# The first group of a head's scores in four column tiles of 32 keys

## The chip, the cores and the metric

The kernel runs on all eight cores of one Trainium2 chip. Each core runs the same program on its own 256 of the 2048 queries and on all keys, in an order of its own; the cores exchange nothing. The metric is the device time of the slowest core in microseconds, as the median of several executions.

## The reference

One transformer layer over x of 2048 tokens by 512 channels, in float32, cut here to what matters:

```python
xn = layernorm(x)                                   # no weight, no bias
q, k, v = rope(xn @ Wq.T), rope(xn @ Wk.T), xn @ Wv.T     # 32 heads of 16 channels
gate = q @ mean of k over chunks of 64 keys         # future chunks out, own chunk always in
allowed = chunk among the 4 largest gates, and key not later than the query
p = softmax(where(allowed, q @ k.T / 4, -1e30))
o = p @ v
o = o * rsqrt(mean(o * o) + 1e-6) * o_norm_weight * sigmoid(xn @ Wg1.T @ Wg2.T)
y = x + o @ Wo.T + routed expert(xn)                # one of 8 low-rank experts per token
```

## The kernel before, in words

The program has three stretches: projections and key sums (to about 145 us), the experts beside the first maxima (to about 160 us), then a loop over the 32 heads (to about 307 us) and a short end with the output projection. The change lies in the loop.

A head's operands stand on the partitions of two stacks: `kstack` (rows of keys, a ring of four heads, filled by DMA from DRAM through SP's queue) and `qstack` (rows of queries and of the mask that says which chunks are allowed and what maximum to subtract). Both are bf16 and 128 rows deep.

TensorE does four things for a head, each in a function of its own:

- `piece(h, n)`, L797, five for a head: scores with the queries as weights, to find the row maxima two heads ahead. Each is four matmuls with 32 columns of weights (32 queries), in the column tiles at 0, 32, 64 and 96, each with 512 moving columns (L810), and up to four small ones of 64 columns that add the causal mask (L815). They write one of two PSUM banks in turn, which VectorE reads with a maximum (L1498). A piece waits until VectorE has read the piece two before it.
- `max_rows(h)`, L775: transposes of mask and maxima (L784), which ScalarE copies into `qstack` (L1193).
- `scores(h, g)`, L818, three groups for a head: the scores again, now with 128 keys as weights and up to 256 queries as moving columns. Groups have the key tiles 1 to 4, then 5, 0, 9, 6, 7, 10, then 8 and 11 to 15. Tiles 0 and 1 get a second matmul of 128 columns that adds the causal mask of the query's own chunk (L834). Tiles 1 to 4 have 256 queries each. The group's last matmul raises `s2_done`, on which ScalarE takes the exponential of the group (L1218) out of one of two pairs of PSUM banks.
- `values(h, g)`, L837: probabilities times values, float32, with 17 columns of weights for a key tile, in one of the four column tiles by `QUAD` (L844). Each is two instructions.

After some heads `merge` (L787, matmuls at L793, 32 columns of weights in four column tiles) brings four heads together, and before some `gates` (L748, 128 columns of weights) computes chunk gates.

Weights of 128 columns (`scores`, `gates`) use the whole array; `piece`, `max_rows`, `values` and `merge` use column tiles.

The order on TensorE is written out by hand in the loop at L1014. For head h it is: scores(h, 0), piece(h+2, 0), values(h-1, 1), piece(h+2, 1), values(h-1, 2), gates (for some h), scores(h, 1), scores(h, 2), piece(h+2, 2), max_rows(h+1), piece(h+2, 3), values(h, 0), piece(h+2, 4), merge (for some h). After head 29 there are no pieces left. scores(h, 0) waits on a semaphore of ScalarE (L826) until max_rows(h) has been copied, and until the exponential of two groups before is done. ScalarE's own order in a head (L1244): exponential 0, the copy of the outputs of the head before (L1226), exponential 1, the copy of max_rows(h+1) (L1193), exponential 2. VectorE's (L1563): maxima of pieces 0 and 1, the choice of chunks for later heads, maxima of pieces 2, 3 and 4.

Of the kernel before, what the change touches and what calls it, by code (L numbers as in the profile page):

```python
# [9 lines left out]
P = 128  # L10
# [21 lines left out]
RING = 4  # L32
# [29 lines left out]
def q_range(j):  # L62

    if j == 0:
        return 0, 128
    if j < 6:
        return 0, 256
    if j < 9:
        return 0, 192
    if j < 13:  # L70
        return 0, 128
    return 64, 128
# [64 lines left out]
def wait(eng, sem, value):  # L137
    if value > 0:
        eng.wait_ge(sem, value)
# [45 lines left out]
def misc_at(what, i):  # L185
    return MISC_USES.index((what, i))
# [13 lines left out]
def build(nc, x, xt, xq, wqkv, wlr, wg2, wo, wa, wb, onorm, br, rope, ropeq, krows, cbias, fut, perm, identf, identb, tri,  # L200
# [8 lines left out]
    with ExitStack() as ctx:  # L209
        def sb(name, shape, dt):  # L210
            return ctx.enter_context(nc.sbuf_tensor(name, shape, dt))
# [26 lines left out]
        idb = sb("idb", [P, P], BF16)  # L238
        tri_sb = sb("tri_sb", [P, CH], BF16)
        own_sb = sb("own_sb", [P, 2, P], BF16)  # L240
# [6 lines left out]
        kstack = sb("kstack", [P, RING, S], BF16)  # L247
        qstack = sb("qstack", [P, NH, NQ], BF16)
# [86 lines left out]
        wide = late[:, 3 * KT * NQ:3 * KT * NQ + QT * D].rearrange("p (t n) -> p t n", t=QT)  # L335
# [117 lines left out]
        def s2_pair(i):  # L453

            b = 2 + 2 * (i % 2)
            return ps[:, b:b + 2, :].rearrange("p b c -> p (b c)")
# [176 lines left out]
        def _(pe):  # L633
# [184 lines left out]
            def scores(h, g):  # L818

                i = NG * h + g  # L820
                wait(pe, exp_done, i - 1)
                if i == 1:

                    pe.wait_ge(e_read, QT)
                if g == 0:
                    pe.wait_ge(misc_read, misc_at("max", h) + 1)  # L826
                dst = s2_pair(i)
                for j in PV_ORDER[g]:
                    at, (q0, q1) = TILE_AT[j][1], q_range(j)
                    mm = pe.matmul(dst[:, at:at + q1 - q0], kstack[:, h % RING, j * P:(j + 1) * P], qstack[:, h, q0:q1],  # L830
                                   start=True, stop=(j > 1))
                    if j <= 1:

                        mm = pe.matmul(dst[:, at + P * j:at + P * j + P], idb[:], own_sb[:, j, :], start=False, stop=True)  # L834
                mm.then_inc(s2_done, 1)

            def values(h, g):  # L837
# [176 lines left out]
            for h in range(NH + 1):  # L1014
                if h < NH:
                    scores(h, 0)
# [10 lines left out]
                if h < NH:  # L1027
                    scores(h, 1)
                    scores(h, 2)
# [764 lines left out]
```

## Time and profile before

| | |
|---|---|
| median of 3 executions | 321.58 us (321.46 to 357.78) |
| the profiled execution | 324.92 us |
| its span on the slowest core (core 5) | 323.1 us |
| spans of the eight cores | 316.2 to 323.1 us |
| TensorE busy | 302.6 us of the span |
| VectorE, ScalarE, GpSimd busy | 227.2, 181.0, 105.2 us |

The span runs from the first to the last instruction of the core; the execution's own time is 1.8 us longer. In the profile PE is TensorE's matmuls, PEld its weight loads, DVE VectorE, ACT ScalarE and POOL GpSimd. A matmul's duration in the records is modelled and holds the time through the array, so that neighbours overlap; the distance from start to start is the measure of what one takes from the engine.

### The profile page before, as it was taken

What the parts mean: (1) busy time and instruction counts of PE and PEld (TensorE: products, weight loads), DVE (VectorE), ACT (ScalarE), POOL (GpSimd) and SP (SyncE); (2) the same over time, 40 slices, a digit from 0 to 9 for tenths busy, and PEclk for the clock granted to TensorE, in tenths of its full rate; (3) what the DMA queues carried; (4) which work ended last, traced back from release to release, by engine and by line L of the source; (5) the groups of instructions that cost most, each with busy time, mean ns of one, the idle gap of its engine ahead of it and who ended that gap; (6) DMA issues with size and microseconds to landing.
All of it is one profiled execution on the core that took longest, in us unless ns stands there. A gap on an engine that the chain in (4) does not pass through costs nothing.

```text
span 323.1 us, 8384 instructions; the slowest of 8 cores (316.2 to 323.1 us)
## 1 busy us (share of the span) xinstructions
PE 302.6 (94%) x3394; PEld 210.0 (65%) x3394; DVE 227.2 (70%) x600; ACT 181.0 (56%) x265; POOL 105.2 (33%) x86
## 2 busy tenths in 40 slices
PE   8599999999979887899989999999999999999975
PEld 8277788887768665674356666656666666666644
DVE  0677989858474463545498998989898888877443
ACT  1504273243214278123268878888887878888860
POOL 0004396690868964220020350304030130310120
PEclk9779999999989979799999999999999999999999
DMA  6998960896032958998824332432333233322001
GB/s 129 318 267 238 275 213 2 197 318 199 2 98 67 206 113 116 256 168 173 231 71 99 99 73 81 99 94 69 91 99 93 58 101 100 88 62 51 2 2 65
DMA packets 28773, 41.07 MB, mean 127 GB/s; under 512 B 7600, under 2 KB 18608, under 8 KB 28096
## 3 DMA queue, kind: packets, MB, share of 16 engines
q1 hardware_dynamic: 28736, 40.54, 49.7%
q8 instruction: 27, 0.44, 0.6%
q14 instruction: 10, 0.08, 0.1%
HBM read 32.83 MB, written 7.70 MB: 125 GB/s over the span
## 4 chain that ended last, share of the span: by engine, by line
PE 55%; POOL 6%; DMA 4%; issue 4%; SPq 2%; DVE 2%; ACT 1%; POOLq 0%; DVEq 0%
PE ps L810 14%; PE ps L830 13%; PE ps L844 13%; PE ps L724 3%; PE ps L944 3%; DMA m_parts<-kmp 2%; POOL arena L480 2%; PE ps L929 2%; DMA qstack<-q_parts 2%; PE ps L1009 2%; PE ps L793 2%; POOL arena L1639 1%; PE ps L784 1%; POOL arena L470 1%; SPq L575 1%
## 5 line engine op out<-in xcount | busy, mean ns | idle before, releaser
L1498 DVE TENSOR_REDUCE arena<-ps 128x1 f32<-128x512 f32 x160 | 104.8, 686 | 25.3 <-PE ps L815 22.3
L1218 ACT ACTIVATE arena<-ps 128x1024 f32<-128x1024 f32 (+1 forms) x96 | 88.0, 918 | 16.1 <-PE ps L830 13.3
L810 PE MATMUL ps<-kstack,qstack 127*32 127x512 bf16 x640 | 73.4, 387 | 0.5 <-DVE arena L1498 0.2
L844 PE MATMUL ps<-arena,vall 128*17 128x256 f32 (+3 forms) x1024 | 63.4, 306 | 0.1
L830 PE MATMUL ps<-qstack,kstack 128*128 128x256 bf16 (+3 forms) x512 | 51.5, 236 | 0.0
L830 PEld LDWEIGHTS ps<-qstack,kstack 128*128 128x128 bf16 x512 | 35.6, 97 | 15.7 <-issue 10.0
L810 PEld LDWEIGHTS ps<-kstack,qstack 127*32 127x32 bf16 x640 | 24.1, 93 | 27.4 <-DVE arena L1498 17.5
L487 POOL TENSOR_SCALAR maskq<-arena 128x256 bf16<-128x256 f32 x7 | 7.5, 1069 | 100.8 <-DVE arena L1491 100.8
L844 PEld LDWEIGHTS ps<-arena,vall 128*17 128x17 f32 x1024 | 35.3, 96 | 7.7 <-ACT arena L1218 1.2
L1106 ACT CAST arena<-arena 128x1024 bf16<-128x1024 f32 (+1 forms) x10 | 9.6, 959 | 38.3 <-POOL arena L1639 38.3
L724 PE MATMUL ps<-wh,xh 128*128 128x512 f32 x64 | 27.3, 427 | 0.6 <-DVE arena L1313 0.6
L724 PE MATMUL ps<-wh,xl 128*128 128x512 f32 x64 | 26.3, 411 | 0.0
L724 PE MATMUL ps<-wl,xh 128*128 128x512 f32 x64 | 26.0, 407 | 0.0
L696 PE MATMUL ps<-xh,wh 128*128 128x512 f32 x56 | 23.2, 414 | 1.9 <-DVE kstack L1374 1.9
L815 PE MATMUL ps<-tri_sb,idb 128*32 128x64 bf16 x256 | 24.8, 194 | 0.0
L696 PE MATMUL ps<-xl,wh 128*128 128x512 f32 x56 | 22.6, 403 | 0.0
L696 PE MATMUL ps<-xh,wl 128*128 128x512 f32 x56 | 22.5, 401 | 0.0
L1193 ACT COPY qstack<-ps 32x512 bf16<-32x512 bf16 (+1 forms) x32 | 17.7, 552 | 6.9 <-PE ps L784 6.1
L470 POOL TENSOR_TENSOR arena<-arena 128x1024 bf16<-128x1024 f32 (+1 forms) x9 | 19.1, 2125 | 2.7 <-ACT arena L1111 2.3
L1098 ACT ACTIVATE vall<-ps,arena 128x512 f32<-128x512 f32 x16 | 11.3, 711 | 14.9 <-PE ps L724 12.5
L1380 DVE TENSOR_REDUCE ksum<-arena 128x16 f32<-128x1024 f32 x8 | 9.8, 1220 | 13.4 <-POOL arena L1639 13.4
L480 POOL TENSOR_TENSOR arena<-arena 128x1024 f32<-128x1024 f32 (+1 forms) x9 | 18.4, 2044 | 1.9 <-ACT arena L1106 1.4
(169 smaller groups left out, 515.1 us busy)
## 6 DMA issues: line engine op xcount, KB each, us to landing
k_parts<-arena SPq DMA_DIRECT2D x16, 384.0 KB, 7.1
kstack<-k_parts SPq DMA_DIRECT2D x32, 192.0 KB, 3.4
kstack<-k_parts SPq DMA_DIRECT2D x32, 128.0 KB, 3.1
qstack<-x SPq DMA_DIRECT2D x3, 1024.0 KB, 12.7
arena<-rope SPq DMA_DIRECT2D x4, 512.0 KB, 13.2
qstack<-xt SPq DMA_DIRECT2D x2, 1024.0 KB, 11.4
kstack<-k_parts SPq DMA_DIRECT2D x32, 64.0 KB, 3.2
qstack<-q_parts SPq DMA_DIRECT2D x12, 128.0 KB, 4.4
```

The costliest lines, as they stand in the source:

```text
L470: ops.tensor_tensor(parts[:, v % 4, :, 2, 0:wd], rot[:, v % 4, :, 0:wd], parts[:, v % 4, :, 1, 0:wd], ALU.subtract).then_inc(lo_done, 1)
L480: ops.tensor_tensor(rot[:, v % 4, :, 0:wd], rot[:, v % 4, :, 0:wd], parts[:, v % 4, :, 0, 0:wd], ALU.subtract).then_inc(res_done, 1)
L696: mm = pe.matmul(pbank(u, half), a[:, 0, k, m * P:(m + 1) * P], b[:, n % 2, k, :], start=(k == 0 and a is wh and b is xh), stop=(k == KT - ...
L724: mm = pe.matmul(ps[:, V_BANKS[t % len(V_BANKS)], :], a[:, n % 2, k, at:at + P], b[:, 1, k, :], start=(k == 0 and a is xh and b is wh), st ...
L810: mm = pe.matmul(o, qstack[0:P - 1, h, q0:q0 + 32], kstack[0:P - 1, h % RING, key:key + BW], start=True, stop=(r > 0), tile_position=(0, at))
L815: mm = pe.matmul(o[:, 0:CH], idb[:, at:at + 32], tri_sb[:], start=False, stop=True, tile_position=(0, at))
L830: mm = pe.matmul(dst[:, at:at + q1 - q0], kstack[:, h % RING, j * P:(j + 1) * P], qstack[:, h, q0:q1], start=True, stop=(j > 1))
L844: mm = pe.matmul(PV[32 * r:32 * r + VW, q0:q1], v4[:, h, j, :], prob[:, i % PROBS, at:at + q1 - q0], start=(j in PV_FIRST), stop=(j in PV_ ...
L1098: nc.scalar.activation(v4[:, :, t, 0:HD], ps[:, V_BANKS[t % len(V_BANKS)], :].rearrange("p (h d) -> p h d", h=NH), ACT.Copy, scale=rstd[:, ...
L1193: nc.scalar.copy(qstack[KR:P, h:heads[-1] + 1:2, :], MISCB[KR:P, 0:NQ * len(heads)].rearrange("p (h c) -> p h c", c=NQ)).then_inc(misc_rea ...
L1218: nc.scalar.activation(prob[:, i % PROBS, 0:WIDTH[g]], s2_pair(i)[:, 0:WIDTH[g]], ACT.Exp, scale=float(HD) ** -0.5).then_inc(exp_done, 1)
L1498: nc.vector.tensor_reduce(mxp[:, h % 2, n:n + 1], S1[i % 2], AX.X, ALU.max).then_inc(s1_read, 1)
```

## The change

In `scores`, the first group (g = 0) is cut along its keys: each matmul with 128 columns of weights becomes four with 32 columns each, at the column tiles 0, 32, 64 and 96, with the same moving columns and the same rows of the output. The same is done to the mask matmul of tile 1. Groups 1 and 2 keep 128 columns of weights (the loop runs once, with position 0). A head's first group so has 20 weight loads and 20 matmuls where it had 5 and 5. Nothing is moved, and no wait is added or taken away.

```diff
                 for j in PV_ORDER[g]:
                     at, (q0, q1) = TILE_AT[j][1], q_range(j)
-                    mm = pe.matmul(dst[:, at:at + q1 - q0], kstack[:, h % RING, j * P:(j + 1) * P], qstack[:, h, q0:q1],
-                                   start=True, stop=(j > 1))
+
+                    wide = P if g else 32
+                    for r in range(0, P, wide):
+                        mm = pe.matmul(dst[r:r + wide, at:at + q1 - q0], kstack[:, h % RING, j * P + r:j * P + r + wide],
+                                       qstack[:, h, q0:q1], start=True, stop=(j > 1), tile_position=(0, r))
                     if j <= 1:
-
-                        mm = pe.matmul(dst[:, at + P * j:at + P * j + P], idb[:], own_sb[:, j, :], start=False, stop=True)
+                        for r in range(0, P, wide):
+                            mm = pe.matmul(dst[r:r + wide, at + P * j:at + P * j + P], idb[:, r:r + wide], own_sb[:, j, :],
+                                           start=False, stop=True, tile_position=(0, r))
                 mm.then_inc(s2_done, 1)
```

## Rows read from the trace of the kernel before

**Rows 1.** The page: busy time of TensorE; the loop's chain, 220 to 230 us

```profile
PE 302.6 (94%) x3394; PEld 210.0 (65%) x3394; DVE 227.2 (70%) x600; ACT 181.0 (56%) x265; POOL 105.2 (33%) x86
...
by line: PE ps L810 34.0%; PE ps L844 29.0%; PE ps L830 27.1%; PE ps L784 4.3%; PE ps L748 3.0%; PE ps L834 2.2%; PE ps L815 1.4%
```

**Rows 2.** Timeline around a first group, 220.6 to 222.4 us (start, length, engine, line)

```profile
220.70 0.58 ACT L1193 COPY qstack<-ps 32x512 bf16<-32x512 bf16 x1
...
221.04 0.10 PEld L810 LDWEIGHTS ps<-kstack,qstack 127*32 127x32 bf16 x4 [0.43 <-DVE arena L1498]
221.04 0.40 PE L810 MATMUL ps<-kstack,qstack 127*32 127x512 bf16 x4
...
221.40 0.10 PEld L830 LDWEIGHTS ps<-qstack,kstack 128*128 128x128 bf16 x1 [0.25 <-issue]
221.43 0.27 PE L830 MATMUL ps<-qstack,kstack 128*128 128x256 bf16 x1
...
221.53 0.22 PE L834 MATMUL ps<-own_sb,idb 128*128 128x128 bf16 x1
...
221.59 0.49 PE L830 MATMUL ps<-qstack,kstack 128*128 128x256 bf16 x3
...
222.01 0.40 PE L810 MATMUL ps<-kstack,qstack 127*32 127x512 bf16 x4
...
222.24 0.20 PE L815 MATMUL ps<-tri_sb,idb 128*32 128x64 bf16 x4
...
222.27 0.39 PE L844 MATMUL ps<-arena,vall 128*17 128x256 f32 x6
```

**Rows 3.** Groups by form, 168 to 299 us: the 256-column matmul of L830

```profile
L830 PE MATMUL ps<-qstack,kstack 128*128 128x256 bf16 x141 | 26.5, 274 | 0.0
```

**Rows 4.** Waits of the weight loads, 172 to 300 us (total, times, longest)

```profile
PEld ps L830 <- issue: 7.7, 27, 0.4
PEld ps L810 <- issue: 5.7, 27, 0.2
PEld ps L830 <- ACT arena L1218: 4.8, 23, 0.2
```

**Rows 5.** Timelines: the first and last of 20 heads like rows 2

```profile
169.69 0.58 ACT L1193 COPY qstack<-ps 32x512 bf16<-32x512 bf16 x1
...
170.38 0.10 PEld L830 LDWEIGHTS ps<-qstack,kstack 128*128 128x128 bf16 x1 [0.25 <-issue]
...
290.48 0.58 ACT L1193 COPY qstack<-ps 32x512 bf16<-32x512 bf16 x1
...
291.17 0.10 PEld L830 LDWEIGHTS ps<-qstack,kstack 128*128 128x128 bf16 x1 [0.25 <-issue]
```

**Rows 6.** Timeline of a head after a merge, 229.9 to 231.9 us

```profile
229.82 0.58 ACT L1193 COPY qstack<-ps 32x512 bf16<-32x512 bf16 x1
...
230.51 0.19 PEld L793 LDWEIGHTS ps<-arena 128*32 128x32 f32 x8 [0.25 <-issue]
...
230.54 0.64 PE L793 MATMUL ps<-arena 128*32 128x256 f32 x8
231.11 0.28 PE L830 MATMUL ps<-qstack,kstack 128*128 128x256 bf16 x1
```

**Rows 7.** Timeline of the gates, small matmuls on the whole array

```profile
223.40 0.27 PEld L748 LDWEIGHTS ps<-mstack,qstack 96*128 96x128 bf16 x8 [0.21 <-DVE arena L1498]
223.40 0.37 PE L748 MATMUL ps<-mstack,qstack 96*128 96x32 bf16 x8
```

**Rows 8.** VectorE in a head, and all engines, 168 to 299 us

```profile
236.65 0.69 DVE L1498 TENSOR_REDUCE arena<-ps 128x1 f32<-128x512 f32 x1 [0.29 <-PE ps L815]
...
168.00:299.00 131.00, 130.66 (x2409) 84.08 (x2405) 112.50 (x354) 107.16 (x156) 26.24 (x30) 1.00 0.33 84
```

## The prediction

> **What bounds the kernel now.** I read the page first: TensorE is busy for 302.6 of 323.1 us, and every engine else for much less [rows 1]. Then the chain of work in a stretch of the loop: every link of it is a TensorE line, the pieces (L810), the values (L844) and the scores (L830) [rows 1]. Over 131 us of the loop TensorE shows 130.66 us busy at a granted clock of 1.00, the level of 2.4 GHz, beside 112.5 us of VectorE and 107.2 of ScalarE [rows 8]. A full TensorE is not one without holes, though, since its records overlap. So the third view is the timeline around one first group, read by starts [rows 2].
>
> There the reader is to see two kinds of seam. Between two operations in column tiles there is none: the piece of 222.01 has 512 moving columns in each of four tiles, which take 512 / 2.4 GHz = 0.213 us, and the mask matmuls of L815 start at 222.24, 0.23 later, the values at 222.27. Four tiles ran beside each other and the next work followed at once. Between weights of 128 columns the first group shows no seam either: starts at 221.43, 221.53 and 221.59, that is 0.10 for 256 columns and 0.06 for 128. But where the group ends there is one: its last three matmuls span 221.59 to 222.08, one lasts 0.274 by its records [rows 3], so the last starts at 221.81 and has streamed its 256 columns at 221.91; the piece starts at 222.01 [rows 2]. So 0.10 us pass between the whole array and column tiles. The other seam is ahead of the group: the piece of 221.04 has streamed at 221.25, the group starts at 221.43, after 0.18 [rows 2].
>
> The waits say that this is so in each head: the loads of L810 stood 5.7 us in 27 times with no releaser, 0.21 each, of which 0.11 is the last stream and 0.10 the seam; those of L830 stood 7.7 us in 27 times, 0.285 each, ahead of first groups, and 4.8 us in 23 times, 0.21 each, ahead of second groups, where the array is switched as well [rows 4].
>
> **The change, part by part.** What it removes: in a head there are now four switches, into and out of the first group and into and out of the second and third, which stand together. The change leaves the latter two and takes the former two.
>
> The way out. The group takes 0.58 us from its first matmul to the piece behind it (221.43 to 222.01) [rows 2]. In column tiles each of the four has the same columns to stream as the array had: 4 x 256 + 128 = 1152, or 0.48 us. The seam of 0.10 goes. What comes on top is a spread: the four tiles get their first instructions one after the other. The bounds: a piece has four loads in 0.10 us, hardly more than one load takes, so the spread can be nothing; behind a semaphore's wait on the sequencer, as the first group has one, the eight loads of a merge take 0.19, one 0.10 of it, so (0.19 - 0.10) / 7 = 0.013 from one to the next [rows 2, 6]. That would be 0.04 for the fourth tile. I take 0.02, between the two, as the later instructions catch up while the tiles stream. So the group takes 0.50 in place of 0.58, and 32 heads give 32 x 0.08 = 2.6 us. With no spread it is 3.2, with 0.04 it is 1.9.
>
> The way in. In an ordinary head I expect nothing. The first group also waits for ScalarE's copy of the maxima: it lasts until 220.70 + 0.58 = 221.28, and the group's first load comes at 221.40, 0.12 later [rows 2]. In the first and the last of 20 heads of this kind the same distance is 0.11 (170.27 to 170.38, 291.06 to 291.17) [rows 5]. By the seam alone the group could start at 221.25 + 0.10 = 221.35; it starts 0.08 later, because of the copy. So the switch is hidden under the copy, and where it goes the copy is late next. The copy itself follows an exponential that waits for the second group, so it comes earlier only by what the first group gives back. The bounds: nothing, or the whole of the seam if the copy is not what holds it, 20 x 0.15 = 3.0 us.
>
> In the other heads the copy is done long before. After a merge, for one, the copy ends at 230.40 and the group starts at 231.11 [rows 6]. There are seven heads after a merge, and four more without this wait (two near the start, the last two). I take the way in as dear as the way out: 11 x 0.10 = 1.1 us, at least 0 where another engine holds these heads. Head 0 is the exception: it follows an expert's matmul on the whole array, so it has no switch ahead of it now and gets one, 0.1 us.
>
> What it adds: 15 loads and 15 matmuls in a head. 20 pairs in 0.50 us is one in 25 ns. On the whole array eight small gate matmuls start within 0.37 less the 0.18 that one lasts, so 0.19 / 7 = 27 ns apart, with their loads of 128 columns between them [rows 7]. In column tiles the rows show much closer pairs, the four of a piece and the eight of a merge. So I cost the added ones at the spread alone; their cover is the streaming of the other three tiles.
>
> A rule of the Trainium skill speaks against this. TensorEngine Tiling (Restrictions and Gotchas) says that column tiling can't be had together with Fast Weight Load, and TensorE: Matmul & The Clock Gate (LDWEIGHTS) gives a load its columns divided by 1.2 GHz, which for 32 columns is an estimate of 27 ns. If the loads of four tiles went one behind another, 20 would take 0.53 us in place of 0.50, and the time would be 1 us above my forecast; against it, the rows of the pieces show four loads in the time of one. It would be a mild case of the third rival.
>
> Downstream: the whole loop is a chain through TensorE, so 0.08 us less in the group shift the second group, the exponential behind it, the copy and the next head. The two engines beside it must follow. VectorE stands still 0.29 us in a head, ahead of the maximum of piece 0 [rows 8], which covers 0.08, and 0.18 too. ScalarE has 131 - 107 us over 28 heads or so, 0.8 in each [rows 8].
>
> The sum: 2.6 + 1.1 - 0.1 = 3.6 us, less 0.2 for two heads after a merge in which something else may be late, so 3.4. The profiled execution took 324.9 us (its span of 323.1 and 1.8 around it) and would take 321.5. The median shown is 321.58, 3.3 less than the profiled execution; the same difference gives 318.2.
>
> **Rivals.** First, more is given back: the copy is not what holds the ordinary heads. For it speaks that the idle time before these loads is put down to no releaser [rows 4, 5]; against it that the load keeps 0.11 to 0.12 from the copy's end. 318.2 - 3.0 = 315.2.
>
> Second, VectorE takes it: piece 4 waits for its maximum of piece 2, and the loads ahead of that piece stood 0.43 us, released by VectorE [rows 2]. For it speaks that it is busy for 86% of the stretch; against it the 0.29 us that it waits for TensorE in each head. If it keeps two thirds of the gain, the time is 320.5, and 321.6 if it keeps all.
>
> Third, slower: the pairs go one behind another. The place is the inside of the first group, the price is the distance of two pairs. From the first load of the group to its matmul it is 0.03 us (221.40 to 221.43) [rows 2]; if a tile's matmul waits so for its load each time, and the tiles take turns, the group takes 20 x 0.031 = 0.62 in place of 0.58, and 32 heads lose 1.3 us: 322.9, or 322.0 with the ways in given back. It decides from 0.58 / 20 = 29 ns on. Its far end is that the matmuls of the four tiles do not overlap at all: 16 x 0.107 + 4 x 0.053 = 1.92 us for a group, 43 us more in all, 364. Against it speaks each piece, which streams 4 x 512 columns in 0.23 us; for it, that no row shows loads and matmuls of four tiles following each other so closely, only bursts of four or eight.
>
> **How the numbers follow.** The forecast has 0.62, the first rival 0.1, the second 0.17, the third 0.11, of which 0.02 for its far end. A measurement of this kernel can tell about 2% from no change, 6.4 us, so under 315.2 or over 328.0. The first rival stands on that edge, and I give faster 0.08; slower needs a distance of some 41 ns ((0.58 + 7.4 / 32) / 20), 0.04; within 2% the rest, 0.88. The range is 315.0, below the first rival, to 321.9, with most of the second and the near end of the third.
>
> **What would show it.** In the profile after: the piece behind a first group starts within 0.02 us of the end of its stream, and the wait of L810's loads with no releaser (27 times, 0.21) is gone; the group takes 0.48 to 0.52 from its first start; four matmuls of one key tile start within 0.04, and again 0.107 later. In ordinary heads the first load still comes 0.11 after the copy's end; after a merge the group starts 0.1 earlier. VectorE's idle time before piece 0 falls from 0.29 to about 0.2. The 26 heads between the two loads of rows 5 take 120.8 us now, 4.65 each with their merges and gates, and would take 0.10 less each, 4.55 [rows 5]. I would be wrong if starts in the group were 30 ns apart throughout, if the copy no longer led the group's start, or if piece 4 moved later against the values before it.

## The result and the profile after

The changed kernel takes 319.68 us (median of 21 executions, 316.87 to 344.96), the kernel before 323.06 in executions beside them (median of 21); the ratio is 0.988, with an interval of 0.985 to 0.991. On the 321.58 us of before that is 3.9 us less, where 3.4 were forecast, and within 2%. The profiled execution took 322.0 us with a span of 320.2. Some executions of either kernel run in a slower state, in which the cores of a die show a lower granted clock (the 344.96 us are one); the ratios leave them out, and though the profiled execution narrowly counts among them, its loop is that of e10, the same kernel profiled outside that state.

The time to the first exponential of the loop differs from core to core and from run to run whatever the kernel (157.8 to 164.9 us on the slowest cores of the profiles below), as nothing ahead of the loop was changed. The loop does not: from its first to its last exponential it takes 146.3 us on each of the eight cores before, and 142.2 or 142.3 after (the starts below are rounded), and from 170 to 295 us the granted clock is 1.00 in the profile of every run. So I read the loop by the starts of its first and last exponential, on the slowest core, first before and then after:

```profile
L1218 ACT ACTIVATE arena<-ps x96: 697/1024/1026, 161.3 to 307.6; 128x1024 f32<-128x1024 f32 x64, 128x640 f32<-128x640 f32 x32
```

```profile
L1222 ACT ACTIVATE arena<-ps x96: 699/1023/1028, 162.5 to 304.6; 128x1024 f32<-128x1024 f32 x64, 128x640 f32<-128x640 f32 x32
```

That is 146.3 us before and 142.1 after: 4.2 us less in the loop. The timeline of the changed kernel around a first group, which answers to [rows 2] (L833 and L837 are now the lines of the scores and their mask, L1502 the maximum):

```profile
215.88 0.58 ACT L1197 COPY qstack<-ps 32x512 bf16<-32x512 bf16 x1
...
216.24 0.40 PE L810 MATMUL ps<-kstack,qstack 127*32 127x512 bf16 x4
...
216.58 0.13 PEld L833 LDWEIGHTS ps<-qstack,kstack 128*32 128x32 bf16 x4 [0.23 <-issue]
216.61 0.29 PE L833 MATMUL ps<-qstack,kstack 128*32 128x256 bf16 x4
...
216.72 0.24 PE L837 MATMUL ps<-own_sb,idb 128*32 128x128 bf16 x4
...
216.77 0.51 PE L833 MATMUL ps<-qstack,kstack 128*32 128x256 bf16 x12
...
217.10 0.41 PE L810 MATMUL ps<-kstack,qstack 127*32 127x512 bf16 x4
...
217.58 0.69 DVE L1502 TENSOR_REDUCE arena<-ps 128x1 f32<-128x512 f32 x1 [0.20 <-PE ps L815]
...
220.98 0.29 PE L833 MATMUL ps<-qstack,kstack 128*32 128x256 bf16 x4
```

The reader is to see four things. The group lasts 0.49 us, from 216.61 to the piece at 217.10, where it lasted 0.58. Its four tiles start within 0.02: four matmuls cover 0.29 where one lasts 0.27. Ahead of it little has changed: the copy ends at 216.46, the first load comes at 216.58, and 0.16 us still pass between the end of piece 4's stream (216.24 + 0.21) and the group, where it was 0.18. And the next head's group starts at 220.98, 4.37 us later.

The waits of the weight loads, as in [rows 4]:

```profile
PEld ps L833 <- ACT arena L1222: 4.8, 23, 0.2
PEld ps L833 <- issue: 4.1, 18, 0.3
```

The row of L810 with no releaser (5.7 us, 27 times) is gone, that of the second groups is as it was, and that of the first groups fell from 27 to 18 times. A head after a merge, to be read beside [rows 6]:

```profile
229.91 0.64 PE L793 MATMUL ps<-arena 128*32 128x256 f32 x8
230.13 0.14 PEld L833 LDWEIGHTS ps<-qstack,kstack 128*32 128x32 bf16 x4
230.34 0.32 PE L833 MATMUL ps<-qstack,kstack 128*32 128x256 bf16 x4
...
230.83 0.43 PE L810 MATMUL ps<-kstack,qstack 127*32 127x512 bf16 x4
```

From the merge's first matmul to the group's it is 0.43 us now, and was 0.57. That is 0.14, more than the seam of 0.10.

### The profile page after: what moved, and what is told of

Same layout as the page of the kernel before. It is cut to its first block, busy times and chain, and to the rows that moved or that the text cites. A ratio compares the mean times of both kernels' runs of the same rounds, so it can differ in the third digit from the quotient of the medians.

```text
span 320.2 us, 9344 instructions; the slowest of 8 cores (312.0 to 320.2 us)
## 1 busy us (share of the span) xinstructions
PE 299.0 (93%) x3874; PEld 217.2 (68%) x3874; DVE 228.0 (71%) x600; ACT 180.9 (57%) x265; POOL 105.3 (33%) x86
## 4 chain that ended last, share of the span: by engine, by line
PE 54%; POOL 6%; DMA 4%; issue 4%; SPq 2%; DVE 2%; ACT 1%; POOLq 0%; DVEq 0%
PE ps L833 13%; PE ps L848 13%; PE ps L810 13%; PE ps L724 3%; PE ps L948 3%; DMA m_parts<-kmp 3%; POOL arena L480 2%; DMA qstack<-q_parts 2%; PE ps L933 2%; PE ps L1013 2%; PE ps L793 2%; POOL arena L1643 1%; PE ps L784 1%; POOL arena L470 1%; SPq L575 1%
## 5 line engine op out<-in xcount | busy, mean ns | idle before, releaser
L1502 DVE TENSOR_REDUCE arena<-ps 128x1 f32<-128x512 f32 x160 | 104.9, 687 | 21.2 <-PE ps L815 17.4
L810 PE MATMUL ps<-kstack,qstack 127*32 127x512 bf16 x640 | 73.8, 385 | 0.7 <-DVE arena L1502 0.4
L833 PE MATMUL ps<-qstack,kstack 128*32 128x256 bf16 (+4 forms) x896 | 52.5, 253 | 0.0
L833 PEld LDWEIGHTS ps<-qstack,kstack 128*32 128x32 bf16 (+1 forms) x896 | 38.2, 97 | 12.0 <-issue 6.1
L848 PEld LDWEIGHTS ps<-arena,vall 128*17 128x17 f32 x1024 | 36.2, 96 | 6.6 <-ACT arena L1222 0.8
L810 PEld LDWEIGHTS ps<-kstack,qstack 127*32 127x32 bf16 x640 | 24.1, 94 | 21.4 <-DVE arena L1502 17.9
```

Of the source, the lines that this page charges most:

```text
L810: mm = pe.matmul(o, qstack[0:P - 1, h, q0:q0 + 32], kstack[0:P - 1, h % RING, key:key + BW], start=True, stop=(r > 0), tile_position=(0, at))
L833: mm = pe.matmul(dst[r:r + wide, at:at + q1 - q0], kstack[:, h % RING, j * P + r:j * P + r + wide], qstack[:, h, q0:q1], start=True, stop= ...
L848: mm = pe.matmul(PV[32 * r:32 * r + VW, q0:q1], v4[:, h, j, :], prob[:, i % PROBS, at:at + q1 - q0], start=(j in PV_FIRST), stop=(j in PV_ ...
L1502: nc.vector.tensor_reduce(mxp[:, h % 2, n:n + 1], S1[i % 2], AX.X, ALU.max).then_inc(s1_read, 1)
```

## The experiments

All lengths of the loop below are read like the two above, from the first to the last exponential of the slowest core. Ratios are to the kernel before on the same chip.

| kernel | pairs in a head | loop, us | ratio (interval) |
|---|---|---|---|
| before | 82 | 146.3 (161.3 to 307.6) | |
| changed | 97 | 142.1 (162.5 to 304.6) | 0.988 (0.985 to 0.991) |
| e1, two tiles of 64 | 87 | 147.0 (164.4 to 311.4) | 1.000 (0.996 to 1.004) |
| e2, third group narrow | 100 | 146.5 (162.9 to 309.4) | 0.999 (0.995 to 1.002) |
| e3, all narrow | 136 | 152.2 (162.4 to 314.6) | 1.015 (1.007 to 1.023) |
| e4, tile by tile | 97 | 154.0 (161.3 to 315.3) | one execution |
| e5, copy in two | 97 | 140.6 (162.3 to 302.9) | 0.979 (0.973 to 0.984) |
| e6, before, copy in two | 82 | 146.3 (163.4 to 309.7) | 1.000 (0.994 to 1.005) |
| e7, all narrow in even heads | 136, 97 | 145.0 (161.3 to 306.3) | 0.997 (0.994 to 1.001) |
| e8, all narrow, no loads of keys | 136 | 145.9 (164.9 to 310.8) | one execution |
| e9, copy in two but for merges | 97 | 140.3 (163.2 to 303.5) | 0.988 (0.982 to 0.994) |
| e10, changed kernel again | 97 | 142.2 (161.7 to 303.9) | 0.990 (0.984 to 0.996) |
| e11, groups 1 and 2 narrow | 118 | 141.5 (157.8 to 299.3) | one execution |
| e12, e9 and more behind merges | 97, 118 | 140.2 (161.3 to 301.5) | 0.977 (0.972 to 0.982) |

The pairs are counted from the code, without gates and merges: for before 20 and 8 in the pieces, 4 transposes, 32 of the values and 18 of the scores. The counts of instructions in some of the expectations below are 3 to 5% too high; these are the right ones.

**Which switch costs: e1.** The first group in two tiles.

```diff
-                    wide = P if g else 32
+                    wide = P if g else 64
```

> The first group in two column tiles of 64 keys in place of four of 32; 10 pairs of load and matmul in a head, not 20. Theory A: what costs the 0.10 us is any change of the width of the tiles, so 64 beside 32 is a switch as 128 beside 32 is. The group takes some 0.58 us up to the next piece as before, with the seam of 0.10 at its end, and the time is that of before within 0.5 us, some 4 us above the four tiles. Theory B: only the step from the whole array to tiles costs it. Then the group takes 0.49 and the next piece follows without a seam, and the loop is 4 us shorter than before, as with four tiles.

```profile
219.90 0.40 PE L810 MATMUL ps<-kstack,qstack 127*32 127x512 bf16 x4
220.26 0.30 PE L833 MATMUL ps<-qstack,kstack 128*64 128x256 bf16 x2
220.37 0.25 PE L837 MATMUL ps<-own_sb,idb 128*64 128x128 bf16 x2
220.43 0.52 PE L833 MATMUL ps<-qstack,kstack 128*64 128x256 bf16 x6
220.88 0.40 PE L810 MATMUL ps<-kstack,qstack 127*32 127x512 bf16 x4
...
224.75 0.30 PE L833 MATMUL ps<-qstack,kstack 128*64 128x256 bf16 x2
```

The last matmuls of the group start at about 220.43 + 0.52 - 0.27 = 220.68 and have streamed at 220.79; the piece starts at 220.88. The seam is there with two tiles as with the whole array, the group takes 0.62 us up to it, where 0.58 were expected, and the head 4.49. Theory A stands: the gain of the change comes from the group having the same width of tiles as its neighbours, not from its being tiled. TensorEngine Tiling (Tiling Modes) of the Trainium skill says that changing the tiling mode, as against the tile, drains the engine; the trace agrees, with 0.09 to 0.10 us for one change.

**What pairs cost, and a limit that I had not seen: e2 and e3.** First the third group alone, with the number of switches as before.

```diff
-                    wide = P if g else 32
+                    wide = 32 if g == 2 else P
```

> The first and second groups on the whole array, the third in four column tiles. The switches in a head stay four (the way out moves from behind the third group to ahead of it), so the difference from before is what small pairs cost: the third group has 6 matmuls with 640 columns in all (0.27 us) and gets 24 pairs. If a pair costs only a spread of 0.02 in a group, the time is that of before within 1 us. If pairs follow each other by 0.013 us, the group takes 0.31 and the time rises by 1.3 us; if by 0.025, it takes 0.60 and the time rises by 10 us.

The loop takes 0.2 us more than before: 18 more pairs in each head, down to 64 columns each, are free. The group itself shows it too: the second and third together take 0.89 us up to the next piece (220.61 to 221.50), and 0.88 where the third is not cut. The expectation had 24 pairs, which are all that the group has then. Now all three groups.

```diff
-                    wide = P if g else 32
+                    wide = 32
```

> All three groups in four column tiles; only the gates, before six of the heads, are left on the whole array. Against the changed kernel this takes away two more switches of 0.10 in 26 heads, 5 us, and adds 39 pairs in a head. Theory A (pairs are hidden while four tiles stream): 4 to 5 us less than the changed kernel, cut by VectorE, which has 0.20 us of idle time in a head left. Theory B (pairs follow each other at 0.025 us): the second and third groups have 52 pairs, 1.3 us in place of 0.79, so a head gains 0.2 and loses 0.5, and the time is some 10 us above the changed kernel.

Both theories fell. A head where nothing stops takes 4.26 us, less than in the changed kernel, so pairs do not follow each other at 25 ns. The loop is 10.1 us longer than the changed one's, the very number of theory B, but that is chance: the waits of TensorE's matmuls with no releaser, of which the changed kernel has none from 170 to 300 us, say why:

```profile
PE ps L833 <- issue: 9.1, 7, 1.9
PE ps L784 <- issue: 1.5, 2, 0.9
...
PE ps L815 <- issue: 0.7, 1, 0.7
PE ps L848 <- issue: 0.2, 1, 0.2
```

These are 11.5 us in 11 stops, on whatever line stands there. Cutting the stretch at the ends of the stops, the counts of matmuls and loads (the x behind the first and the second number) come out alike:

```profile
188.89:193.23 4.34, 3.72 (x128) 3.30 (x127) 3.89 (x12) 3.24 (x5) 1.78 (x1) 1.00 0.42 94
193.23:198.09 4.86, 4.14 (x126) 3.34 (x126) 3.67 (x16) 3.93 (x7) 0.00 (x0) 1.00 0.36 84
198.09:204.01 5.92, 4.04 (x126) 3.02 (x127) 4.07 (x15) 3.85 (x6) 1.07 (x1) 1.00 0.29 69
...
285.61:291.50 5.89, 4.08 (x126) 3.09 (x126) 3.42 (x7) 3.70 (x5) 0.00 (x0) 1.00 0.28 70
```

They are 252 to 255, which with the waits of the sequencer, not counted here, can make 256 instructions. The page says in what portions instructions come, here in e3:

```profile
q8 instruction: 41, 0.67, 0.8%
```

0.67 MB in 41 packets is 16 KB each, that is 64 bytes for each of 256. That it is TensorE's program is borne out by the same row elsewhere: 27 packets in the kernel before, 31 in the changed one, 36 in e11 and 41 here, for 6788, 7748, 9092 and 10244 recorded matmuls and loads, which is one packet for each 256 begun. So TensorE stopped where a packet of its program ended and the next was not there, though not at every such place: from the stop that ends at 204.01 to that at 237.36 the same count is 2019, and from 247.93 to 280.89 it is 2017, each 8 times 252. It asked for 272 instructions in a head of 4.26 us, 64 in a us; the changed kernel asks for 194 in 4.37, 44 in a us.

**Is it the mean rate, the dense parts or the other transfers: e7, e8, e11.**

```diff
-                    wide = P if g else 32
+                    wide = P if g and h % 2 else 32
```

> All groups in tiles of 32 in the even heads alone, in the odd ones only the first group. In the kernel with all narrow, heads take 4.26 us or, in stretches, 5 to 6 us, with stops of TensorE 256 instructions apart. TensorE asks for about 66 instructions in a us there and 46 in the changed kernel; here it is 56. Theory A (the supply of instructions is limited to some 60 in a us): no or few stops, even heads at 4.26 to 4.30 us, the loop 1 to 2 us shorter than the changed kernel's. Theory B (the burst within a head is what cannot be supplied): stops remain in the even heads, and the time lies between the changed kernel and all narrow.

```diff
-            for h in range(NH - RING):
-                sp.wait_ge(s2_done, NG * (h + 1))
-                load_stack(h + RING)
...
-                    pe.wait_ge(ld_stack[h % RING], 48 * (h // RING + 1))
+                    pe.wait_ge(ld_stack[h % RING], 48)
...
-                    wide = P if g else 32
+                    wide = 32
```

> All groups narrow, and the loads of keys from DRAM within the loop of heads left out, so that heads 4 to 31 compute with the keys of heads 0 to 3. Theory A (the loads share the DMA engines with the fetches of instructions and make them late): the stops go and every ordinary head takes 4.26 us; the loop is some 8 us shorter than with all narrow and the loads. Theory B (a fetch of 256 instructions takes too long by itself): stops of 0.5 to 2 us remain at the same places.

```diff
-                    wide = P if g else 32
+                    wide = P if g == 2 else 32
```

> The first and second groups in tiles of 32, the third on the whole array. Two switches are left in a head, as in the changed kernel, and TensorE gets 21 more pairs, 244 instructions in a head of 4.37 us, 56 in a us. Theory A (stops come once TensorE asks for more than some 60 in a us on the average): heads at 4.37 us without stops, the time of the changed kernel. Theory B (a fetch of 256 instructions starts some 140 ahead and takes 2.5 us, so that the dense part of a head, about 100 in a us, runs dry): stops of up to 0.5 us in stretches of heads, the time 1 to 4 us above the changed kernel.

By the same row of the waits, added over its lines, TensorE stood 11.5 us in e3, 4.0 in e7, 6.3 in e8 and 0.5 in e11. With a mean of 54 instructions in a us e7 still stops, against its theory A, though the even heads take 4.26 us where nothing stops. With the loads of keys left out, 5.2 us of the 11.5 go, and 6.3 stay: both theories of e8 had a part. In e11, at 55 in a us in every head, stops are few and short. So a mean rate alone does not decide, since e7 and e11 have the same; nor do the loads alone. The packets' own times in the traces say what the loads do. Over all eight cores e3 and e8 have 87 stops each of 0.15 us or more with no releaser, and the packet starts 2.2 to 3.2 us (e3) and 2.2 to 2.9 us (e8) before the stop ends, 2.5 in the median in both. But from the end of one stop to the start of the next packet 2.7 us pass in the median of e3, and 2.3 in e8. So the loads of keys make the packet start later; they add nothing to the time from its start to the end of the stop. What lets a packet start stays open. What is shown is the place of the stops, at multiples of 256 instructions, and that they begin between the 44 in a us of the changed kernel and the 55 of e11.

e11 shows something else. Its ordinary heads take 4.26 us (266.38 to 270.64) with as many switches as those of the changed kernel, which take 4.37:

```profile
266.38 0.29 PE L833 MATMUL ps<-qstack,kstack 128*32 128x256 bf16 x4
270.64 0.29 PE L833 MATMUL ps<-qstack,kstack 128*32 128x256 bf16 x4
...
281.16 0.30 PE L848 MATMUL ps<-arena,vall 128*17 128x64 f32 x4
281.21 0.31 PE L833 MATMUL ps<-qstack,kstack 128*32 128x256 bf16 x2
281.28 0.29 PE L848 MATMUL ps<-arena,vall 128*17 128x128 f32 x2
```

The second group starts at 281.21 in the tiles that have no values left, while the last values still come in the others at 281.28. Its exponential starts earlier, and the copy behind that. The switch has moved behind the second group, where neither waits for it. The whole loop is only 0.6 us shorter than the changed one's: in the six heads with gates, which stand on the whole array ahead of the second group, there are now four switches in place of two, and they take 4.68 us and more in place of 4.56 and more; the stops come on top.

**Do tiles need neighbours in the program: e4.** The same 20 pairs, but all of the first tile, then all of the second, and so on.

```diff
-                for j in PV_ORDER[g]:
-                    at, (q0, q1) = TILE_AT[j][1], q_range(j)
...
-                    wide = P if g else 32
-                    for r in range(0, P, wide):
+                wide = P if g else 32
+                for r in range(0, P, wide):
+                    for j in PV_ORDER[g]:
+                        at, (q0, q1) = TILE_AT[j][1], q_range(j)
```

> The first group in four column tiles as in the change, but ordered tile by tile: all matmuls of the first tile, then all of the second, and so on. Theory A (instructions start in the order of the program, so tiles stream beside each other only if neighbours in the program go to different tiles): the group takes nearly 4 x 0.48 = 1.9 us, 1.4 more in each head, and the time is 40 to 46 us above the changed kernel. Theory B (each tile runs ahead by itself): the time of the changed kernel within 2 us.

```profile
220.71 0.27 PE L832 MATMUL ps<-qstack,kstack 128*32 128x256 bf16 x1
220.82 0.22 PE L835 MATMUL ps<-own_sb,idb 128*32 128x128 bf16 x1
220.83 0.32 PE L832 MATMUL ps<-qstack,kstack 128*32 128x256 bf16 x2
220.95 0.22 PE L835 MATMUL ps<-own_sb,idb 128*32 128x128 bf16 x1
220.95 0.32 PE L832 MATMUL ps<-qstack,kstack 128*32 128x256 bf16 x3
221.07 0.22 PE L835 MATMUL ps<-own_sb,idb 128*32 128x128 bf16 x1
221.08 0.32 PE L832 MATMUL ps<-qstack,kstack 128*32 128x256 bf16 x4
221.20 0.22 PE L835 MATMUL ps<-own_sb,idb 128*32 128x128 bf16 x1
```

Neither theory. The mask matmul is each tile's second, and the four start at 220.82, 220.95, 221.07 and 221.20: each tile begins 0.125 us after the one before it, not 0.48 and not at once. The second tile starts (220.83) just after the first has started its second matmul (220.82), while three more of the first tile, all ahead of it in the program, have still to start. So a tile does start out of the program's order, but not before the tile ahead of it is down to its last three. The group ends 3 x 0.125 later, and the loop takes 11.9 us more than the changed one's, 0.37 for each of 32 heads. Going round the tiles with each matmul, as the change does, is worth more than the two seams.

**What holds an ordinary head: e5 and e6.** The copy in two, first the head's own rows.

```diff
-                nc.scalar.copy(qstack[KR:P, h:heads[-1] + 1:2, :],
-                               MISCB[KR:P, 0:NQ * len(heads)].rearrange("p (h c) -> p h c", c=NQ)).then_inc(misc_read, 1)
+                if len(heads) > 1:
+                    nc.scalar.copy(qstack[KR:P, h, :], MISCB[KR:P, 0:NQ]).then_inc(own_read, 1)
+                n = len(heads) - 1
+                nc.scalar.copy(qstack[KR:P, heads[n], :], MISCB[KR:P, NQ * n:NQ * (n + 1)]).then_inc(misc_read, 1)
```

> The changed kernel with ScalarE's copy of the maxima cut in two: first the rows of the head itself, with a semaphore of their own on which the first group waits, then those of two heads ahead. The wait of the first group ends some 0.2 us earlier, and ScalarE works 0.16 us more in a head. Theory A (in ordinary heads the copy holds the first group): the group starts right behind piece 4, without the 0.14 to 0.16 us that still stand there, until VectorE is full, which it is at 4.26 us for a head; ordinary heads take 4.26 to 4.30 in place of 4.37, the loop is some 2 us shorter than the changed kernel's. Theory B (something else holds it): heads stay at 4.37 us.

```profile
214.79 2.62 DVE L1508 TENSOR_REDUCE arena<-ps 128x1 f32<-128x512 f32 x4
...
215.16 0.36 ACT L1202 COPY qstack<-ps 32x256 bf16<-32x256 bf16 x1
215.44 0.36 ACT L1204 COPY qstack<-ps 32x256 bf16<-32x256 bf16 x1
215.52 0.40 PE L811 MATMUL ps<-kstack,qstack 127*32 127x512 bf16 x4
...
215.75 0.28 PE L837 MATMUL ps<-qstack,kstack 128*32 128x256 bf16 x4
...
219.95 0.28 PE L837 MATMUL ps<-qstack,kstack 128*32 128x256 bf16 x4
```

The first group starts at 215.75, 0.02 behind the stream of piece 4 (215.52 + 0.21): the 0.16 us were the copy's. The head takes 4.20 us, and VectorE now takes four maxima without a pause, so it is the bound: its timeline has no wait for TensorE from 214.79 to 219.95. I had put that bound at 4.26, too high by 0.06. The loop is 1.5 us shorter than the changed one's.

> The kernel before with the same cut of the copy. Theory A (the copy ended the wait 0.06 us behind the switch of the array): an ordinary head gains the 0.05 to 0.06 us between the copy and the seam of 0.10, 4.40 in place of 4.45, about 1 us in 20 heads, and the seam of 0.10 ahead of the group stays. Theory B (the copy is not it): 4.45 as before.

In the kernel before, ordinary heads take 4.42 us in place of 4.46 (starts of the first group at 219.06 and 223.48), a little less gain than expected, and heads with a merge take more, 5.10 in place of 5.04 from one second exponential to the next; the loop is the same 146.3. That the merge waits there for the second half of the copy is borne out by e9 below, where heads with a merge go back from the 4.87 of e5 to 4.82. So the copy was worth next to nothing while the switch stood behind it, and 0.17 us in a head once the switch was gone.

**A faster version: e9, e10, e12.** The copy in two only where no merge follows (the cut is against e5, and the wait of the first group follows the same condition), with the changed kernel as it is on the same chip.

```diff
+def split_rows(h):
+    return len(rows_of(h)) > 1 and merge_after(h - 1) is None
...
-                if len(heads) > 1:
+                if split_rows(h):
```

> The changed kernel with the copy cut in two only in heads without a merge ahead of the next group; where a merge stands there, one copy for both heads as in the change, since the merge waits for the second half and with the cut heads with a merge took 4.87 in place of 4.82 us. Theory A (the second half's later end holds the merge): heads with a merge are back at 4.82 us, ordinary ones stay at 4.20, and the loop is 0.3 us shorter than with the cut everywhere, some 1.9 us shorter than the changed kernel's. Theory B (VectorE is full and gives back nothing): heads with a merge stay at 4.87, the time is that of the cut everywhere.

> The changed kernel itself, on the same chip as the others of this call. Its loop takes the same as in the profile after, 157.7 us from the first exponential to the end of the span on every core, and its ratio to the kernel before is 0.985 to 0.991.

By its loop e10 repeats the changed kernel (142.2 us), and e9 is 1.9 us shorter (140.3), as expected. By the whole time the two can't be told apart here (0.988 and 0.990), because what comes ahead of the loop scatters by more.

```diff
-                    wide = P if g else 32
+                    wide = 32 if g == 0 or (g == 1 and h and merge_after(h - 1) is not None) else P
```

> The changed kernel with the copy cut in two where no merge follows, and with the second group in tiles of 32 as well, but only in the seven heads behind a merge. In the kernel with groups 0 and 1 narrow, heads with a merge took 4.71 in place of 4.82 us, since the second group started in the tiles that the values had left. Theory A (in these heads TensorE is the bound, and 21 more pairs in every fourth head do not empty its instructions): they take 4.71 us, the others stay as they are, the loop is 0.7 us shorter than with the cut alone and 2.6 us shorter than the changed kernel's; ratio to the kernel before about 0.980. Theory B (VectorE takes it back in the next head, or a stop appears): the loop within 0.2 us of the cut alone.

From the timeline of a head behind a merge, in e9 and then in e12: its first group, its second group, the piece behind its third, and the first group of the next head:

```profile
230.25 0.32 PE L841 MATMUL ps<-qstack,kstack 128*32 128x256 bf16 x4
...
232.16 0.34 PE L841 MATMUL ps<-qstack,kstack 128*128 128x256 bf16 x2
...
233.04 0.40 PE L815 MATMUL ps<-kstack,qstack 127*32 127x512 bf16 x4
...
234.50 0.28 PE L841 MATMUL ps<-qstack,kstack 128*32 128x256 bf16 x4
```

```profile
228.31 0.32 PE L841 MATMUL ps<-qstack,kstack 128*32 128x256 bf16 x4
...
229.93 0.31 PE L841 MATMUL ps<-qstack,kstack 128*32 128x256 bf16 x2
...
231.10 0.40 PE L815 MATMUL ps<-kstack,qstack 127*32 127x512 bf16 x4
...
232.56 0.28 PE L841 MATMUL ps<-qstack,kstack 128*32 128x256 bf16 x4
```

The number is that of theory B: from one first group to the next it is 4.25 us in both, and the loop takes 140.2 us, as in e9. But it is not VectorE that takes the gain back. The second group starts 1.62 us after the first in e12 and 1.91 in e9, and the piece behind the third group 2.79 after it in both: the switch now stands between the second and third group, and TensorE gets as far in the same time.

Nor was theory A tested, since the narrow group went into the wrong head. The 4.71 us of e11 are those of the head that ends with a merge, and its gain lies ahead of the merge. The merge starts 0.15 us after the copy of the maxima has ended, in the changed kernel as in e11, and that copy follows the second exponential. From the head's first group to the merge it is 4.37 us in the changed kernel, 4.26 in a head of e11 without stops, whose own second group is narrow, and 4.36 in e12 as in e9, where that group is on the whole array. Whether the narrow group would gain the 0.1 us in these seven heads was not run.

By the ratio e12 is the fastest that ran (0.977), beside e5 with 0.979, and e9's loop is as short. All three are faster than the kernel before, and by their loops 1.5 to 1.9 us faster than the change.

## Why the prediction came out as it did

The forecast was 318.2 us for a kernel at 321.58, a ratio of 0.990; 0.988 was measured. In the loop 3.4 us were forecast and 4.2 came.

- The way out: the term was 2.6 us, by a group of 0.50 in place of 0.58. It takes 0.49, and the fourth tile follows the first by the 0.02 taken; 32 x 0.09 is 2.9.
- The way in, ordinary heads: nothing was expected, and 0.16 us still stand there. That the copy holds them was the reasoned step most in need of a test, and e5 gives it: without the copy's second half the group follows piece 4 at once.
- The way in after a merge: here a size was off. I priced the seam alone, 0.10, and 0.14 came. With the same width on both sides a tile needn't wait for the others: the group starts in the first tile while the merge still streams in the last. Of the 0.8 us by which the loop gained more than forecast, seven such heads make 0.3, the way out another 0.3, and the 0.2 that I had taken off for heads where something is late was not lost.
- Head 0 lies ahead of the loop as measured here. Its new switch is there, as forecast with 0.1: from the expert's last matmuls to the group it is 1.06 us (160.68 to 161.74), and was 0.97 (159.61 to 160.58).
- The 26 heads between the two loads of [rows 5] take 117.65 us now (171.22 to 288.87), 0.12 less each, where 0.10 was said.
- The added pairs: costed at the spread, and e2 shows 18 more in a head free. But the step looked for their cost in the array alone. e3, e7 and e11 show that the supply of the program is a resource too, with stops at multiples of 256 instructions; the change stays below it, and the prediction didn't know that there was such a limit. With 136 pairs in a head, in e3, the stops turn the gain into a loss.
- VectorE's idle time fell from 0.29 to 0.20, as was said.
- The rivals: the first is out, by e5 and by the 0.16 that still stand. The second is out for this change, as VectorE had 0.20 left, though it is what bounds e5. The third is out, with four starts within 0.02. The estimate from the Trainium skill (TensorEngine Tiling, Restrictions and Gotchas, for column tiles without Fast Weight Load, and TensorE: Matmul & The Clock Gate, LDWEIGHTS, for the time of a load) was 0.53 us for the group if loads took turns; the trace has 0.49, and four loads of 0.10 us within 0.13 (216.58), so they did not. A slower kernel did come out of narrow groups, in e3, but by a way that none of the rivals had.

## What to carry to other kernels

Count the changes of tile width in the order of TensorE's program, not the matmuls that use the whole array: a group that stands alone between tiles of 32 is cheaper cut into the same tiles, round the tiles with each matmul, while groups that stand together can share one change. A switch hidden under another wait gives nothing when it goes, but it is what makes that wait worth shortening. And a cut that multiplies instructions is free only as long as the program can be brought in: look for stops with no releaser at equal counts of instructions.

## What the runs showed of the hardware that I had not expected

- The array stood 0.09 to 0.10 us between tiles of 64 and of 32 columns, as between the whole array and tiles (e1).
- TensorE stopped for up to 1.9 us, at multiples of 256 instructions (251 to 255 recorded ones between two stops), when it asked for 64 in a us (e3), and 5.2 of 11.5 us of it went with the loads of keys (e8). A packet of 256 started 2.2 to 3.2 us before the stop ended, with the loads and without.
- Tiles of one width start their next work each by itself: 0.14 us were gained at a merge where the seam was 0.10, and a second group started 0.07 ahead of the last values (e11).
- In a program ordered tile by tile a tile began 0.125 us after the one before, a matmul of 256 columns and little more (e4).
